# The turned copy of y behind a selective scan, shared between ScalarE and VectorE

## The diff under test

ScalarE's copy takes the first four of a block's eight rows, and VectorE copies the other four directly behind `rows`, with a signal of its own; `yc` waits for that signal too.

```diff
         d_turned = signal("d_turned", "a")
+        d_turned_low = signal("d_turned_low", "v")
...
                     a.wait_ge(d_yc, done(i, b - 2))
-                    y = R[3][CM:P, 0:N].rearrange("p (w h) -> p h w", h=S)[:, ds(ROWS * b, ROWS), :]
-                    a.activation(by_row(tile(4 + p))[CM:P], y, ACT.Copy).then_inc(d_turned, 1)
+                    y = R[3][CM:P, 0:N].rearrange("p (w h) -> p h w", h=S)[:, ds(ROWS * b, HALF), :]
+                    a.activation(by_row(tile(4 + p))[CM:P, 0:HALF], y, ACT.Copy).then_inc(d_turned, 1)
...
                     pe.wait_ge(d_norm, done(i, b - 2))
                     pe.wait_ge(d_rows, done(i, b))
                     pe.wait_ge(d_turned, done(i, b))
+                    pe.wait_ge(d_turned_low, done(i, b))
                     product(2 * p, [(cen64, static(tile(4 + p)))]).then_inc(d_yc, 1)
...
                     v.scalar_tensor_tensor(out=tile(4 + p)[0:CM], in0=flat(2, b)[0:CM], scalar=col("Dsum", rows=slice(0, CM)),
                                            in1=flat(3, b)[0:CM], op0=ALU.mult, op1=ALU.add).then_inc(d_rows, 1)
+                    y = R[3][CM:P, 0:N].rearrange("p (w h) -> p h w", h=S)[:, ds(ROWS * b + HALF, HALF), :]
+                    v.tensor_copy(by_row(tile(4 + p))[CM:P, HALF:ROWS], y).then_inc(d_turned_low, 1)
```

## What the kernel has to compute

```python
y02 = ys[:, 0] + ys[:, 2, :, ::-1]
y13 = ys[:, 1] + ys[:, 3, :, ::-1]
y = y02.reshape(Bb, Cm, Hh, Ww) + y13.reshape(Bb, Cm, Ww, Hh).transpose(0, 1, 3, 2)
mu = y.mean(axis=1, keepdims=True)
var = y.var(axis=1, keepdims=True)
y = (y - mu) / jnp.sqrt(var + 1e-05) * ln_g[None, :, None, None] + ln_b[None, :, None, None]
y = y * z
return conv1x1(y, out_proj_w)
```

## The kernel as it stood

| | before |
|---|---|
| median of 3 runs | 3413.01 us (3411.94 to 3418.46) |
| profiled execution | 3419.73 us, span 3417.9 us |
| PE busy | 2925.3 us (86%) |
| DVE busy | 2292.0 us (67%) |
| ACT busy | 2207.2 us (65%) |
| POOL busy | 645.8 us (19%) |
| turned copy, L832 ACT, 48 times | median 1552 ns |
| `rows`, L1484 DVE, 48 times | median 1004 ns |

### One profiled run, no edit

The page is one execution under the profiler, slowest core; times in us unless marked ns, Lnnn a source line. Parts: engine busy times, 40 slices in busy tenths (PEclk is TensorE's granted clock), DMA queues, the critical chain, the costliest instruction groups (busy, mean ns, idle before and its releaser), DMA issues.

```text
span 3417.9 us, 56407 instructions
## 1 busy us (share of the span) xinstructions
PE 2925.3 (86%) x18996; PEld 1546.4 (45%) x18996; DVE 2292.0 (67%) x2743; ACT 2207.2 (65%) x2537; POOL 645.8 (19%) x420
## 2 busy tenths in 40 slices
PE   3787987979988898798998989877999888988799
PEld 2344445335544444534554444443555444453355
DVE  4668766677467775677655966767756596676772
ACT  1787755547678764646766875554768786664574
POOL 0025300610003510160000450024000154004200
PEclk9999998989999999898998999999999999999999
DMA  2000565700110058460020015854003002766201
GB/s 64 27 0 0 152 177 165 176 21 0 56 47 1 27 144 215 134 162 10 0 83 20 0 43 149 236 137 117 10 0 102 0 0 71 184 202 166 59 0 56
DMA packets 158330, 274.46 MB, mean 80 GB/s; under 512 B 19843, under 2 KB 120902, under 8 KB 158150
## 3 DMA queue, kind: packets, MB, share of 16 engines
q1 hardware_dynamic: 158150, 272.02, 29.8%
HBM read 194.07 MB, written 77.88 MB: 80 GB/s over the span
## 4 chain that ended last, share of the span: by engine, by line
PE 64%; DVE 16%; ACT 8%; issue 7%; DMA 2%; POOL 1%; SPq 0%; DVEq 0%; ACTq 0%; POOLq 0%
PE psum L1008 32%; PE psum L1028 8%; PE psum L1284 7%; DVE work L1466 5%; PE psum L1059 3%; PE psum L1076 3%; DVE psum L1457 3%; DVE work L1451 2%; PE psum L1079 2%; PE psum L1221 2%; PE psum L1242 2%; PE psum L1229 1%; DMA work<-scratch_dwc 1%; ACT work L913 1%; DVE work L1551 1%
## 5 line engine op out<-in xcount | busy, mean ns | idle before, releaser
L273 DVE SCALAR_TENSOR_TENSOR region<-region,cols 128x768 f32<-128x768 f32 x288 | 293.0, 1017 | 22.8 <-DVE region L273 9.8
L1008 PE MATMUL psum<-region,m_fc 128*128 (+1 forms) x768 | 289.9, 501 | 19.6 <-DVE region L1658 11.7
L701 POOL TENSOR_TENSOR work<-work,region 128x768 f32<-128x768 f32 x96 | 174.5, 1818 | 509.6 <-DVE work L1451 509.6
L1284 PE MATMUL psum<-work,m_fc 128*128 128x384 f32 x768 | 270.6, 486 | 0.0
L961 ACT ACTIVATE work<-psum,cols 128x768 f32<-128x768 f32 x192 | 173.0, 901 | 137.9 <-PE psum L1008 137.3
L730 POOL TENSOR_TENSOR region<-work,region 128x768 f32<-128x768 f32 x48 | 87.0, 1813 | 923.8 <-DVE work L1630 923.8
L1008 PE MATMUL psum<-work,m_avg 128*128 128x384 f32 x576 | 227.3, 519 | 21.0 <-ACT work L862 10.2
L1521 DVE SCALAR_TENSOR_TENSOR work<-region,cols,work 128x768 f32<-128x768 f32 x192 | 200.7, 1045 | 16.5 <-ACT work L893 8.5
L1008 PEld LDWEIGHTS psum<-region,m_fc 128*128 128x128 f32 x768 | 139.0, 192 | 145.8 <-ACT work L961 46.7
L682 POOL MEMSET region<- 128x98 f32 (+1 forms) x20 | 4.4, 218 | 1041.5 <-DVE region L1652 618.0
L1284 PEld LDWEIGHTS psum<-work,m_fc 128*128 128x128 f32 x768 | 145.9, 190 | 101.8
(11 more groups left out here) (236 smaller groups left out, 6877.6 us busy)
## 6 DMA issues: line engine op xcount, KB each, us to landing
work<-scratch_cpe SPq DMA_DIRECT2D x192, 196.0 KB, 4.0
work<-scratch_dwc SPq DMA_DIRECT2D x192, 196.0 KB, 4.1
work<-scratch_lepe SPq DMA_DIRECT2D x192, 196.0 KB, 3.9
region<-in_tab_ch SPq DMA_DIRECT2D x192, 192.0 KB, 3.8
region<-in_x SPq DMA_DIRECT2D x48, 384.0 KB, 3.3
region<-in_tab_tok SPq DMA_DIRECT2D x48, 384.0 KB, 3.2
out<-work SPq DMA_DIRECT2D x48, 384.0 KB, 2.3
scratch_cpe<-region SPq DMA_DIRECT2D x44, 392.0 KB, 4.5
```

The source lines that it names most:

```text
L273: eng.scalar_tensor_tensor(out=tgt, in0=prow(k, b, *TAPS[n]), scalar=tap_weight(conv, TAPS[n]), in1=tgt, op0=ALU.mult, op1=ALU.add).then_i ...
L701: g.tensor_tensor(tile(2 + p), tile(p), flat(2, sweep_block(sweep, b)), ALU.mult).then_inc(c["du"], 1)
L1008: last = pe.matmul(psum[:, bank + s, 0:HC], weights[:, :], moving(s), start=(n == 0), stop=(n == len(terms) - 1))
L1284: last = pe.matmul(psum[:, 4 + s, 0:HC], fc2[:, P * j:P * (j + 1)], static(tile(4 + j))(s), start=(j == 0), stop=(j == 3))
```

## Forecast, written ahead of the run

TensorE with the loop that feeds it was taken to bound the kernel, not ScalarE. 3413 - 1.5 (shorter ScalarE copy) + 1 (image heads) + about 1 (small pushes) gave 3414 us, range 3406 to 3422 us.

## Measured

Slower: a run takes 0.94% more time than it did.

The changed kernel took 3448.97 us (median of 4 runs, 3439.07 to 3452.33), the kernel before 3412.53 us (median of 4, 3411.94 to 3418.46). The ratio is 1.0094, with a 95% interval of 1.0071 to 1.0118: slower by 24 to 40 us, where 3406 to 3422 us had been forecast.

A forecast was written before the change was run, and what follows sets the result against it.

The forecast's parts named there:

- the price of the new VectorE copy: VectorE, behind `rows`: copying 384 elements takes about 0.5 us, up to 0.8 us if the stride costs what it costs ScalarE.
- The other side, as named: Slower if VectorE's copy takes over 0.9 us or slows the gate: 0.4 us per pair of blocks, 3423 us; chance 0.20.
- ScalarE's shorter copy: ScalarE's turned copy, outside the loop that bounds: halving it gives back a few hundredths of a microsecond per block, 1 to 2 us in all.
- ScalarE's half: ScalarE's copy of half the elements: estimated at 1.55 / 2, about 0.78 us.
- The head of an image: First centring waits for `rows` and VectorE's copy, 1.5 to 1.8 us instead of 1.55: 0 to 0.3 us an image.
- The margin of the residual: VectorE's residual ended 0.93 us ahead of the projection waiting for it, so pushed back by the copy it still just fits.

## Afterwards

### Why the prediction was wrong

**The main cause.** The copy that the change puts on VectorE is held by GpSimd's gate. It takes 0.51 us when GpSimd is idle and 2.02 us (median) when it starts during the gate. It then ends 0.38 us after the gate does (372.97 against 372.59 us), and stands between `rows` and the residual, which the next projection needs. VectorE's round becomes 5.05 us against a block period of 4.26 us before, for about nine blocks in each of four images (36 of the 48 copies are held): 28.7 us more in the stage, of 32.6 us between the profiled spans. With the same copy moved ahead of the normalisation, and nothing else changed but that it repeats the waits of `rows`, it took 0.54 us and the kernel's ratio to before was 1.0004 (0.9987 to 1.002), against 1.0094 (1.0071 to 1.0118) for the change as made. With half as many elements in the copy's place it still took 1.83 us, so it is held until the gate ends and not slowed in proportion.

The Trainium skill says the same: "SBUF — State Buffer", in its section "Who interferes with whom", has VectorE's second pair of ports into on-chip memory shared with GpSimd, a copy able to draw on both pairs, and whichever engine starts first keeping the shared one for its whole instruction while the other is fully blocked. The trace agrees: the copy, started second, ends after the gate by its own last 0.38 us, and by 0.18 us when it has half as many elements. Which ports it uses is in no trace.

**The step that failed** is the price of the new VectorE copy. The prediction took 0.5 us, up to 0.8 us, for 384 elements from the 1.00 us of `rows` for 768 and ScalarE's time for the stride, and set it against 0.93 us between the end of the residual and the projection that waits for it. The size of the copy alone was right (0.51 to 0.53 us). What was missing is that its duration depends on what GpSimd does at that time. In the timeline before, the gate started at 345.31 us and ran for 2.32 us, and `rows` ended at 345.94 us: a copy right behind `rows` had to start inside the gate. By its end, 347.63 us, and 0.38 us more, it would end at 348.01 us, and the residual of 1.13 us behind it at 349.14 us, 1.21 us past the 347.93 us at which the projection had started.

**The clue that wasn't read.** The gate itself took 2.32 us beside `rows` and 1.80 us (1802 ns, its least) without it, before the change as after. The first gate of the image, which `rows` overlapped by 0.83 us (336.73 to 337.56) and not by 0.63 (345.31 to 345.94), took 2.51 us. In the same section, the Trainium skill has a VectorE instruction with two SBUF inputs contend with a GpSimd instruction that reads SBUF; `rows` has two such inputs, and the 0.52 us agree with it. The two engines were in each other's way in this very stretch already.

**The other side, as named.** The prediction's way to a slower kernel was a copy of over 0.9 us, or a gate slowed by the copy, worth 0.4 us in each pair of blocks, 3423 us. The first half came true by another mechanism and four times as large: a pair of blocks lost 2 x 0.79 = 1.6 us. The second half did not: the gate kept its 2.32 us. The gate, which started first, held the copy.

**What was right.** ScalarE's shorter copy gives back next to nothing, since TensorE and the loop that feeds it (average, root, normalisation, gate, projection) set the period: before the change TensorE worked through 8.26 us of the 8.53 us of two blocks. With VectorE's half left out altogether, two blocks still took 8.52 us, the projection still waited 0.27 us for the gate, and the stage shrank by 1.8 us; 1 to 2 us had been forecast for the kernel, a size that these runs are too coarse to confirm (ratio 1.0007, 0.9985 to 1.0028). ScalarE's half took 0.87 us and not the estimated 0.78, which changed nothing. The head of an image did turn to wait for VectorE's copy, but at 325.55 + 0.51 = 326.06 us it was ready 1.66 us after the stage began, within the 1.5 to 1.8 us forecast.

**The margin of the residual** was narrower than the 0.93 us that the prediction read off one block. A reduce of 0.82 us in the copy's place, not held by the gate, still made the projection wait 0.30 us for the residual, and the stage 6.6 us longer than before. Two terms were left out. The projection started 0.26 us after the residual's end (363.33 against 361.93 + 1.14 = 363.07), which leaves 0.67 of the 0.93 us. And the residual began 1.89 us after `rows` (360.04 to 361.93) where it had begun 0.93 us after it (344.94 to 345.87): an instruction of 0.82 us pushed it back by 0.96 us. 0.96 - 0.67 is the 0.3 us of the wait; the whole kernel, at a ratio of 1.0007 (0.9989 to 1.0024), doesn't resolve this loss.

### What to carry to other kernels

Before moving work onto VectorE, look at the timeline for what GpSimd does at the spot where the new instruction will stand: a copy between two tiles of on-chip memory that started inside the gate here waited for its end, and its price was the rest of that operation plus 0.38 of its own 0.51 us. Then place it where VectorE idles and GpSimd does too, here ahead of the instruction that releases GpSimd, or use an operation that isn't held, as the reduce wasn't. And ask first what the relieved engine was worth: here ScalarE idled beside a loop that never went through the copy.

### What the runs showed of the hardware that wasn't expected

- The hold is of the one-input copy, not of VectorE reads as such: beside the same gate the copy of 384 elements took 2.02 us and the reduce of 384 elements 0.82 us. With GpSimd out of the way the copy is the faster one, 0.51 us. The Trainium skill, "VectorE: DVE Perf Modes", section "The perf-mode tier table", lets an fp32 copy run at twice the rate of a reduce; 0.51 against 0.82 us, 1.6 times less, points the same way.
- Reading a column of the image (one element in 96) took longer than reading in order. ScalarE took 1.55 us for 768 such elements and 0.87 us for 384, 1.8 ns for each element more, while its Exp over 768 elements in order, also from on-chip memory to on-chip memory, took 0.84 us in all. On VectorE the turned copy of 384 elements took 0.51 us; another copy in the same kernel, which reads in order and writes each element twice, took 0.353 us for 384 on 128 partitions. The Trainium skill, "SBUF — State Buffer", section "Door 1: The DMA port swizzle", says that every step to a new 16-byte line of SBUF costs extra; elements 384 bytes apart fit that, but no run varied the stride.
